# An unread identity product beside the 32-row steps of the narrow attentions

## What was changed

The host's schedule keeps a list of what the array did lately ("lived"), with 0.5 of its time for a 32-row step, 0.75 for one that has company, and 1 for most others. When a 32-row step of kind scores (or max in self-attention) is placed, the other pair of row tiles is idle, and the list over the last 3.4 us of the simulated time comes to less than 0.6, the step gets a companion: ahead of its own two products goes one product of 32 rows of the identity with the identity (bf16, 512 columns), on one row tile of the other pair, into a free PSUM bank that nobody reads. The other pair counts as taken until the step ends; that bank's next 32-row user waits on a semaphore for the companion. The branch for a "warm" product of its own needs a value below 0.0 and is never taken.

```diff
+LOOK_BACK, WARM_NS = 3400.0, 216.0
+LIVELY = 0.0
+COMPANY = 0.6
...
+def array_work(st, ns):
+
+    if st.kind in ("mods", "fold"):
+        return 0.05 * ns
+    if st.mode == "row32":
+        return (0.75 if st.beside is not None else 0.5) * st.ns
+    if st.a is not None and st.a.cross and st.kind in ("scores", "values", "norm", "v"):
+        return 0.6 * st.ns
+    return st.ns
...
+    def liveliness():
+
+        work = 0.0
+        for start, end, amount in reversed(lived):
+            if end <= now - LOOK_BACK:
+                break
+            work += amount * min(1.0, (end - now + LOOK_BACK) / max(1.0, end - start))
+        return work / LOOK_BACK
...
+            if best is None and eng == "pe" and now >= max(row_free) and liveliness() < LIVELY:
...
+            if eng == "pe" and mode == "row32" and (kind == "scores" or kind == "max" and not st.a.cross) and row_free[1 - st.p] <= st.start \
+                    and liveliness() < COMPANY:
+                spots = [b for b in range(BANKS) if is_free(bank_state[b], "pe") and not spot <= b < spot + 2
+                         and company_in.get(b, (0, 0.0))[1] < now - 250]
+                spots.sort(key=lambda b: is_free(bank_state[b ^ 1], "pe"))
+                if spots:
+                    st.beside = spots[0]
+                    row_free[1 - st.p] = st.end
+                    companions += 1
+                    st.company_left = company_in.get(st.beside, (0, 0.0))[0]
+                    company_in[st.beside] = companions, st.end
+                    st.beside_after = list(bank_state[st.beside][1])
+            if eng == "pe":
+                lived.append((st.start, st.end, array_work(st, ns)))
...
+                    st.company_left = max(st.company_left, company_in.pop(b, (0, 0.0))[0] if st.mode == "row32" else 0)
...
+                    if st.company_left > company_seen:
+                        company_seen = st.company_left
+                        pe.wait_ge(company, company_seen)
+                    if st.beside is not None:
+                        for x in st.beside_after:
+                            if fresh("pe", x):
+                                pe.wait_ge(*done(x))
+                        rows = slice(64 - 64 * st.p, 96 - 64 * st.p)
+                        nc.tensor.matmul(banks[:, st.beside, :].rearrange("p (k c) -> p k c", c=P), ident[rows, :],
+                                         ident[rows, :].unsqueeze(1).broadcast_to([32, 4, P]), start=True, stop=True)\
+                            .then_inc(company, 1)
```

More of the change, by code:

```diff
@@ L119, in __init__ @@
         self.bank, self.bank_after, self.frees, self.slot_after = None, [], [], []
-        self.of = None
+        self.beside, self.beside_after, self.company_left = None, [], 0
 FIRST_SOONER = [0.0]
@@ L728, in schedule @@
     waiting = {"max": 0, "scores": 0}
-    row_free = [0.0, 0.0]
+    row_free, lived = [0.0, 0.0], []
+    companions, company_in = 0, {}
     events, now, left = [0.0], 0.0, len(pl.steps)
@@ L830, in schedule @@
                 best = (cost, kind, st, spot)
+            if best is None and eng == "pe" and now >= max(row_free) and liveliness() < LIVELY:
+                spot = [b for b in range(BANKS) if is_free(bank_state[b], "pe")]
+                if spot and lived:
+                    st = Step("warm", "pe", 0.0, WARM_NS, [])
+                    st.bank, st.n, st.start = spot[-1], sum_kind(pl, "warm"), now
+                    st.bank_after = list(bank_state[st.bank][1])
+                    st.end = free["pe"] = now + WARM_NS + (SWITCH_NS if mode != "full" else 0)
+                    mode = "full"
+                    lived.append((now, st.end, WARM_NS))
+                    order["pe"].append(st)
+                    push(st.end)
+                continue
             if best is None:
@@ L1040, in build @@
             sems[name] = sem(name + "_done")
-        stored = sem("stored")
+        stored, company = sem("stored"), sem("company_kept")
         def done(st):
@@ L1206, in _ @@
                 pe.wait_ge(consts_made, 3)
+                company_seen = 0
                 for st in order["pe"]:
@@ L1211, in _ @@
                             pe.wait_ge(*done(x))
-                    if kind == "mods":
+                    if st.company_left > company_seen:
[9 more added lines that the diff above has]
+                            .then_inc(company, 1)
+                    if kind == "warm":
+                        last = nc.tensor.matmul(bank(st).rearrange("p (k c) -> p k c", c=P), ident[:],
+                                                ident[:].unsqueeze(1).broadcast_to([P, 4, P]), start=True, stop=True)
+                    elif kind == "mods":
                         if st.chunk:
```

## The program it belongs to

```python
h = modulate(ln(x), shift_sa, scale_sa)
q = ln(_heads(h, H)) * qn_w + qn_b
k = ln(_heads(h, H)) * kn_w + kn_b
v = _heads(h, H)
attn = jax.nn.softmax(jnp.einsum('bhqd,bhkd->bhqk', q, k) * scale, axis=-1)
h = _unheads(jnp.einsum('bhqk,bhkd->bhqd', attn, v))
x = x + gate_sa[:, None, :] * h
```

## Where the time went without the edit

| what | before |
|---|---|
| time, median of three runs | 2181.78 us |
| time of the profiled execution | 2197.05 us |
| span of the profiled execution | 2195.3 us |
| mean granted TensorE clock | 0.967 |
| TensorE matmul busy | 2057.6 us (94%) |
| VectorE busy | 1386.0 us (63%) |
| ScalarE busy | 1218.4 us (56%) |
| chain that ended last: PE, DVE, ACT | 55%, 8%, 6% of the span |

### Profiler output for the unedited kernel

How to read it: one execution, slowest core, us unless ns; L and a number is a source line. 1 busy time by engine, 2 the same in 40 slices (tenths; PEclk the granted TensorE clock), 3 DMA queues, 4 the chain that set the end, 5 groups by cost and what they waited for, 6 DMA issues and landing times.

```text
span 2195.3 us, 34205 instructions
## 1 busy us (share of the span) xinstructions
PE 2057.6 (94%) x14330; PEld 747.3 (34%) x14330; DVE 1386.0 (63%) x1878; ACT 1218.4 (56%) x1535; POOL 645.9 (29%) x368
## 2 busy tenths in 40 slices
PE   6999999999999988888899999999999998888897
PEld 3333333333444322223333333333344442222232
DVE  5877787776776678875464445444344447887642
ACT  2444444444566577667664444444455555776775
POOL 2566666667222000000013545444520000000000
PEclk8999999999999899889999999999999999998998
DMA  7000000000100100000000000000000000000000
GB/s 194 1 1 1 1 1 1 1 1 1 40 1 1 47 10 1 1 1 1 1 15 1 1 1 1 1 1 1 1 1 1 1 1 0 1 1 1 1 5 15
DMA packets 29866, 19.76 MB, mean 9 GB/s; under 512 B 21072, under 2 KB 26896, under 8 KB 29200
## 3 DMA queue, kind: packets, MB, share of 16 engines
q1 hardware_dynamic: 29280, 15.47, 2.8%
q10 hardware_dynamic: 432, 2.10, 0.2%
HBM read 16.51 MB, written 1.05 MB: 8 GB/s over the span
## 4 chain that ended last, share of the span: by engine, by line
PE 55%; DVE 8%; ACT 6%; issue 2%; POOLq 0%; POOL 0%; DVEq 0%; ACTq 0%
PE banks L1352 8%; PE banks L1375 7%; PE banks L1332 6%; PE banks L1383 6%; DVE neg_max L1761 5%; PE banks L1267 5%; PE banks L1428 4%; PE banks L1410 4%; ACT probs L1575 3%; PE banks L1435 2%; PE banks L1250 2%; PE banks L1255 2%; PE banks L1392 2%; PE banks L1358 2%; PE banks L1312 1%
## 5 line engine op out<-in xcount | busy, mean ns | idle before, releaser
L1761 DVE TENSOR_REDUCE neg_max<-banks 128x2 f32<-128x1024 f32 (+1 forms) x640 | 711.4, 1134 | 328.4 <-PE banks L1332 327.4
L1575 ACT ACTIVATE probs<-banks 128x1024 f32<-128x1024 f32 (+1 forms) x640 | 643.6, 1022 | 419.0 <-PE banks L1358 305.9
L1873 POOL TENSOR_TENSOR probs<-probs 128x1024 f32<-128x1024 f32 x192 | 462.0, 2431 | 336.6 <-PE banks L1375 284.1
L1352 PE MATMUL banks<-qk 64*128 64x512 bf16 (+1 forms) x2048 | 313.4, 386 | 41.5 <-DVE neg_max L1761 19.6
L1332 PE MATMUL banks<-qk 64*128 64x512 bf16 (+1 forms) x2048 | 303.1, 387 | 22.5 <-DVE neg_max L1761 9.5
L1375 PE MATMUL banks<-probs,vs 128*32 128x512 f32 x2048 | 246.0, 598 | 0.5 <-ACT probs L1575 0.3
L1877 POOL TENSOR_TENSOR heads_out<-heads_out,recip 128x512 f32<-128x512 f32 x32 | 40.6, 1268 | 699.2 <-ACT recip L1593 699.2
L1863 POOL TENSOR_TENSOR rope_buf<-rope_buf 128x512 f32<-128x512 f32 (+1 forms) x104 | 128.4, 1253 | 245.0 <-DVE rope_buf L1712 245.0
L1352 PEld LDWEIGHTS banks<-qk 64*128 64x128 bf16 (+1 forms) x2048 | 87.0, 94 | 332.9 <-issue 105.3
L1332 PEld LDWEIGHTS banks<-qk 64*128 64x128 bf16 (+1 forms) x2048 | 91.7, 94 | 211.6 <-issue 53.6
L1383 PE MATMUL banks<-probs,vs 128*32 128x512 f32 x1024 | 149.5, 659 | 1.3 <-ACT probs L1575 0.9
(11 more groups left out here) (164 smaller groups left out, 2378.5 us busy)
## 6 DMA issues: line engine op xcount, KB each, us to landing
wide_cross<-cross_in SPq DMA_DIRECT2D x2, 1536.0 KB, 7.3
region<-kept_in SPq DMA_DIRECT2D x2, 768.0 KB, 4.3
wide_self<-self_in SPq DMA_DIRECT2D x1, 1536.0 KB, 6.6
wide_self<-self_in ACTq DMA_DIRECT2D x1, 1024.0 KB, 5.0
xs<-x_in SPq DMA_DIRECT2D x4, 256.0 KB, 6.6
wide_self<-self_in SPq DMA_DIRECT2D x16, 64.0 KB, 5.9
wide_cross<-cross_in SPq DMA_DIRECT2D x16, 64.0 KB, 6.9
out<-xs SPq DMA_DIRECT2D x4, 256.0 KB, 2.4
```

Of the source, the lines that this page charges most:

```text
L1352: last = nc.tensor.matmul(banks[0:nk, st.bank + j, :], k_side(G, st.p, kl)[rows, lo:lo + nk], q_side(G, st.p, ql)[rows, :], start=n == 0, ...
L1575: last = nc.scalar.activation(probs[0:a.nk, st.slot, :, :], banks[0:a.nk, st.fill.bank:st.fill.bank + 2, :], ACT.Exp, scale=a.scale)
L1761: last = nc.vector.tensor_reduce(to, src, AXIS_X, ALU.max, negate=True)
L1873: last = nc.gpsimd.tensor_tensor(so_far, so_far, probs[:, G.probs[st.p, st.t].slot, :, :], ALU.add)
```

## On the chip

New time over old: 1.0097, so slower.

The changed kernel takes 2213.11 us (median of 10 runs, 2199.09 to 2215.25), the kernel before 2194.93 us (10 runs, 2178.03 to 2196.74). The ratio taken over all runs is 1.0097, 95% interval 1.0071 to 1.0123 (the medians alone give 1.0083): slower by about 1%. The two profiled executions took 2212.02 and 2197.05 us, and both have a mean granted clock of 0.967.

A forecast was written before the change was run, and what follows sets the result against it. In the narrow attentions VectorE sets the pace at the full clock, and TensorE is the limit once the clock falls. Saving about 22 us against about 5 back makes 17 us less: 2164 us, range 2132 to 2194.

The forecast's parts named there:

- Falls averted, 22 us: Narrow attentions: companions on idle rows, placed where little is done, avert some clock falls, not all; about 22 us saved.
- What there was to win: Narrow attentions: five to seven clock falls, 7 us lost in one, some half as long, cost about 40 us.
- The prediction's own doubt: Narrow attentions: the clock drop may follow idle time that one 32-row product per step hardly fills; no separate size.
- A taken row pair and bank and added waits, 5 us: Some hundreds of narrow-attention steps: taken row pair, bank and added waits, mostly hidden behind VectorE, cost about 5 us.
- The way to the other side: Falls as before; companions delay other-pair steps about 0.2 us each, take banks from maxima: about 2200 us; over 1% slower, chance 0.15.

## Looking back

### Why the prediction was wrong

The prediction was 2164 us, faster by 17: some of the clock's falls averted (22 us saved) against a few microseconds of added waits (5 back). The kernel came out at 2213 us. The forecast set out from 2181.78 us, the median of three runs, of which two (2178.12 and 2181.78) lie near the lowest time of the kernel before; its ten runs give 2194.93, so 13 us of the distance to 2213 are the base. Against a base measured at the same clock the change costs 15.5 us where 17 less were forecast. Of those 32.5 us, 22 are falls that weren't averted, and 10.5 are a price of 15.5 instead of 5.

**The main cause of the loss: the order of the steps, which the prediction took as fixed.** The diff looks like an added instruction, but it also sets row_free of the other pair, the note in the host's scheduler of when that pair of row tiles is free. Each reservation holds the next step of that pair back in the simulation, by up to the 222 ns that it gives a 32-row step (317 where it adds a change of the array's mode); another step goes first, and from there the schedule is another one: from the first L1 samples on, 549 of the 2334 places in TensorE's order hold another step. With that order alone, and not one identity product sent out, the kernel took 2209.3 us against 2195.1 (ratio 1.0078). With the products alone, in the old order, it took 2185.9 us (0.9977). At equal mean clock the order costs about 13 us of the 15.5.

**How the order costs it.** Most of it lies in L1's cross-attention, 137.2 us instead of 125.8. The host's schedule, in which TensorE's clock never changes, has the opposite sign for that stretch, 125.6 us instead of 126.9. (The landmarks of that stretch are the 9th and the 16th of the 32 products that GpSimd makes in every kernel.) In the new order the clock falls twice, and for longer, where it fell once. Windows of the kernel before (busy us of PE, PEld, DVE, ACT, POOL; granted clock):

```profile
1008.00:1012.00 4.00, 3.61 (x32) 1.19 (x32) 3.27 (x8) 2.83 (x5) 1.28 (x1) 1.00 0.00 0
1012.00:1016.00 4.00, 2.79 (x27) 1.34 (x30) 3.77 (x10) 3.58 (x5) 0.00 (x0) 0.92 0.01 4
1016.00:1020.00 4.00, 4.00 (x30) 1.35 (x23) 2.89 (x9) 2.12 (x6) 0.00 (x0) 0.50 0.00 0
1020.00:1024.00 4.00, 3.85 (x27) 1.40 (x25) 1.47 (x5) 2.81 (x5) 0.60 (x1) 0.72 0.00 0
1024.00:1028.00 4.00, 4.00 (x38) 1.21 (x30) 2.81 (x4) 2.36 (x4) 0.67 (x1) 1.00 0.00 0
1028.00:1032.00 4.00, 3.69 (x28) 1.29 (x24) 1.28 (x2) 4.00 (x7) 0.00 (x0) 1.00 0.02 6
...
1040.00:1044.00 4.00, 2.62 (x10) 1.25 (x8) 1.89 (x3) 1.01 (x2) 0.00 (x0) 1.00 0.00 0
1044.00:1048.00 4.00, 2.83 (x8) 0.98 (x8) 1.38 (x2) 2.85 (x4) 0.00 (x0) 1.00 0.00 0
```

The same of the changed kernel:

```profile
1008.00:1012.00 4.00, 2.86 (x36) 0.95 (x36) 2.48 (x6) 3.38 (x5) 1.27 (x1) 1.00 0.00 0
1012.00:1016.00 4.00, 4.00 (x28) 1.76 (x24) 2.85 (x8) 1.32 (x2) 0.00 (x0) 0.57 0.00 0
1016.00:1020.00 4.00, 2.47 (x24) 0.89 (x27) 3.27 (x8) 3.72 (x6) 0.00 (x0) 0.86 0.01 4
1020.00:1024.00 4.00, 4.00 (x36) 0.83 (x28) 1.86 (x3) 1.37 (x2) 0.00 (x0) 0.50 0.00 0
1024.00:1028.00 4.00, 3.82 (x21) 1.13 (x17) 1.45 (x6) 1.59 (x3) 0.00 (x0) 0.50 0.00 0
1028.00:1032.00 4.00, 3.76 (x18) 1.42 (x18) 1.49 (x3) 2.11 (x6) 1.27 (x1) 0.50 0.00 0
```

In the changed kernel TensorE is busy 2.86 of 4 us, and the clock falls to the 1.2 GHz level; it is busy 2.47 of 4, and the clock falls again and stays at 0.50 for the next slices, in which TensorE is the limit and VectorE and ScalarE starve. In the kernel before it is busy 2.79 of 4, the clock falls, and it is back at 1.00 from 1024 us on. A slack slice isn't enough to foretell a fall: the kernel before keeps 1.00 at 2.62 and 2.83 of 4 us, from 1040 to 1048 us. Over the stretch it is 27 us of low clock against 7. A kernel with the new order around that stretch alone took 136.9 us there, with 27 us of low clock; when 63 unread whole-array products filled TensorE's idle time and no other step moved, the low clock went to 3 us and the stretch to 130.2. The old order, filled too, took 127.3. So about 8 of the 11 us are the clock's; the other 3 are the order's by another way, which stays open. The Trainium skill, "TensorE: Matmul & The Clock Gate", section "What's actually happening", says that the array is throttled by default and that activity releases the throttle. The falls behind the two least busy slices and the filled run agree. The same page of the Trainium skill, section "Terms", prices throttled time at one minus the clock's share, which gives an estimate of 10 us for 20 us more at 1.2 GHz; the runs show 8. L3's new order costs too, 296.7 us instead of 290.9 at 24 us of low clock, and 3.7 of that in the host's own schedule already; the kernel before had 41 us of low clock there and took 297.8, so between the profiled runs this price doesn't show.

**Falls averted, 22 us: wrong.** Both profiled executions have a mean clock of 0.967, and the changed kernel's ten runs have 0.965 to 0.974: on balance nothing was won. What there was to win wasn't the error: between its runs at 0.979 and at 0.967 the kernel before gains about 19 us with some 53 us less of low clock, and at that rate the 113 us or so that its profiled run spends at the lower clock in the narrow attentions are worth 40 us, an estimate that meets the prediction's. The prediction's own doubt, that the clock may fall for idle time which a product beside a step hardly fills, was the right reading: companions go out only beside a step that goes out anyway, and add nothing to the time in which TensorE has nothing to send. Its idle time was 137.7 us of the span before and is 142.8 after. 165 of them went out, three of them between 1016 and 1020 us, in the least busy of the changed kernel's slices above, and the clock fell again. One of the three, in the timeline of TensorE:

```profile
1018.09 0.38 PE L1272 MATMUL banks<-ident 32*128 32x512 bf16 x1
1018.09 0.41 PE L1418 MATMUL banks<-qk,ck 32*77 32x512 bf16 x2
```

It runs beside its host in the same 0.4 us; TensorE's busy time, as the union, is what it was. With 145 such products in the old order 9 of 10 runs had a clock of 0.975 or more, against 8 of the 24 of the kernel before that ran with them, so they may hold it in places; but a kernel without any product, in which the pair was reserved in L3 alone, also had 0.970 to 0.980, so whether the products did it stays open. In the new order they didn't: 0.967 in the profiled run with them and in the one without.

**A taken row pair and bank and added waits, 5 us: too small, by the row pair.** The products and their waits are within it: at equal clock the 165 products cost 2.6 us in the new order, and 145 cost about 4 in the old one. The taken pair isn't: through the order it brings about 13 us.

**The way to the other side** was about 2200 us, from a clock that falls as often as before and companions that delay the other row pair by 0.2 us each. That is 18 us above the base of the forecast, and the kernel came out 18 above its own; the direction and the clock (147 us of low time in both profiled runs) were right, the size was luck. The delay stands in the host's simulation and acts through the order that comes out of it. A low clock that moves to a worse place through a new order wasn't among the cases.

### What to carry to other kernels

Where a scheduler on the host writes the order, an edit to its bookkeeping is a change of the whole program behind it: list how many places of each engine's order change before any cost is added up, and test the order without the new instruction. A lower TensorE clock costs by its place: at equal mean clock a kernel was 13 us slower, and about 8 us of such a loss came with 20 us of low clock that had moved to where TensorE is the limit. What held the clock here were whole-array products in the time in which TensorE had nothing to send; an unread product beside a running one doesn't lengthen its busy time. Whether 32-row products in the idle time would have done as well was not measured. Filling paid only where much low clock was to be won: 6.7 us with 24 us of it gone, and a loss of 1.5 us with 7.

### What the runs showed of the hardware

One program's time follows its mean granted clock from run to run: of 72 runs of the kernel before, 13 at 0.975 or more took 2177.6 to 2184.5 us, and 58 at 0.971 or less 2190.7 to 2200.4. All 72 have the same order of steps, so medians alone can mislead at differences of this size; runs at equal clock separated order from products.

A product on an idle row tile is nearly free in time (0.38 us beside 0.41, starting with it); the Trainium skill, "TensorEngine Tiling (Array Packing)", section "Key Properties", says that tiles can run in parallel, and the rows agree. The sum of many isn't free: at equal mean clock a kernel with 281 of them took 13 us more than the kernel before. Which part of that is the products, which the waits for their banks and which another place of the low clock was not measured.
